# A mixture of experts and linear attention on one core: stores of eight row blocks in one DMA, SiLU read from PSUM, and a bias step at another place

## The diff under test

The outputs of four tiles (eight blocks of 128 rows) are put side by side in SBUF and stored by one DMA. The row order in `expert_out` changes with that, so the gather index is made by bit operations, and half of the output buffers share memory with `goh`. The gate part and the linear part of the w1 product go to different PSUM banks, each with its own semaphore. ScalarE applies SiLU to the gate part in PSUM, and VectorE caps SiLU's result in the product instead of the gate ahead of it; the linear part is capped by an operation of its own. ScalarE loads fewer table entries for each body. The addition of 1 to a half of b1, with the wait for b1's load, goes from the start of VectorE's program to the pause of the routing stage, after the first two sequences, and SyncE's store of b1 goes behind the spills of the first group.

```diff
-        gate_lin = pair("gate_lin", [P, 2, 2 * FT])
+        lin = pair("lin", [P, 2 * FT])
-        yo = pair("yo", [P, 2 * E], n=BUFS)
+        yos = [sb("yo", [P, 2 * BUFS * E])[:], goh[:, :, :].rearrange("p c n -> p (c n)")]
+        yo = [yos[q // BUFS][:, q % BUFS * 2 * E:(q % BUFS + 1) * 2 * E] for q in range(BODY)]
...
-            sp.wait_ge(bias_ready, 1)
-            sp.dma_start(b1_row, b1s[:]).then_inc(b1_kept, 16)
...
             with sp.Fori(0, GSEQ // 2) as i:
                 for u in range(2):
                     store_xc(i * 2 + u, u)
+            sp.wait_ge(bias_ready, 1)
+            sp.dma_start(b1_row, b1s[:]).then_inc(b1_kept, 16)
...
-            def store_rows(g, i, q):
+            def store_rows(g, i, b):
-                sp.wait_ge(y_ready, ready(i * BODY + (g * NT + q)))
-                sp.dma_start(yd[g][ds(i * (BODY * 2 * FT) + q * 2 * FT, 2 * FT), :].rearrange("(p s) e -> p (s e)", p=P),
-                             yo[q % BUFS][:]).then_inc(y_stored[q % BUFS], 16)
+                q = b * BUFS
+                sp.wait_ge(y_ready, ready(i * BODY + (g * NT + q + BUFS - 1)))
+                sp.dma_start(yd[g][ds(i * (BODY * 2 * FT) + q * 2 * FT, BUFS * 2 * FT), :].rearrange("(p s) e -> p (s e)", p=P),
+                             yos[b]).then_inc(y_stored[b], 16)
...
                     for q in range(BODY):
                         load_rows(g, i + 1, rows, q)
-                        store_rows(g, i, q)
+                        if q % BUFS == BUFS - 1:
+                            store_rows(g, i, q // BUFS)
...
             def swish(n, q):
-                act.wait_ge(up_ready, n + 1)
+                act.wait_ge(g_done, n + 1)
                 act.wait_ge(h_ready, since(n, 1))
-                act.activation(silu[q % 2][:], gate_lin[q % 2][:, 0, :], ACT.Silu, scale=ALPHA).then_inc(silu_ready, 1)
+                act.activation(silu[q % 2][:], GLB[q % 2][:, 0:2 * FT], ACT.Silu, scale=ALPHA).then_inc(silu_ready, 1)
...
-                at = experts(n, BODY + 2 * AHEAD)
+                out = experts(n, BODY)
+                second = seconds(n + 2 * AHEAD, BODY // 2 - (AHEAD // 2 if last else 0))
...
-                pe.wait_ge(up_ready, since(n, 1))
-                for h in range(2):
-                    for c in range(2):
-                        m = pe.matmul(GLB[q % 2][:, (2 * c + h) * FT:(2 * c + h + 1) * FT],
+                for c, (B, emptied, done) in enumerate(((GLB, silu_ready, g_done), (LNB, lin_ready, l_done))):
+                    pe.wait_ge(emptied, since(n, 1))
+                    for h in range(2):
+                        m = pe.matmul(B[q % 2][:, h * FT:(h + 1) * FT],
                                       wslot[q % BUFS][:, h * WROW + c * FF:h * WROW + (c + 1) * FF],
                                       xT[q % BUFS][:, h * FT:(h + 1) * FT], start=True, stop=True)
-                m.then_inc(up_done, 1)
+                    m.then_inc(done, 1)
...
-            dve.wait_ge(b1_loaded, 16)
-            TS(b1s[:, FF:], b1s[:, FF:], 1.0, None, ALU.add).then_inc(bias_ready, 1)
...
             def pause():
                 last_places(SLOTS - 1, SLOTS - 1)
                 scales(1)
+                dve.wait_ge(b1_loaded, 16)
+                TS(b1s[:, FF:], b1s[:, FF:], 1.0, None, ALU.add).then_inc(bias_ready, 1)
...
-                dve.wait_ge(up_done, n + 1)
-                dve.wait_ge(silu_ready, since(n, 1))
+                dve.wait_ge(l_done, n + 1)
                 dve.wait_ge(h_ready, since(n, 1))
-                TT(gate_lin[u][:, :, :], GLB[u].rearrange("p (c r) -> p c r", c=2),
-                   limit[:].unsqueeze(2).broadcast_to([P, 2, 2 * FT]), ALU.min).then_inc(up_ready, 1)
+                TS(lin[u][:], LNB[u][:, 0:2 * FT], 1.0 - LIMIT, 1.0 + LIMIT, ALU.max, ALU.min).then_inc(lin_ready, 1)
...
-                STT(hid[u][:], gate_lin[u][:, 1, :], 1.0 - LIMIT, silu[u][:], ALU.max, ALU.mult).then_inc(h_ready, 1)
+                STT(hid[u][:], silu[u][:], SILU_MAX, lin[u][:], ALU.min, ALU.mult).then_inc(h_ready, 1)
```

More of the change, by code:

```diff
@@ L12 @@
+import math
 from contextlib import ExitStack
@@ L48 @@
 LIMIT, ALPHA = 7.0, 1.702
+SILU_MAX = LIMIT * ALPHA / (1.0 + math.exp(-LIMIT * ALPHA))
 DEN_MIN = 1e-6 * float(D) ** 0.5
@@ L107, in build @@
         b1s = sb("b1s", [NE, 2 * FF])
-        limit = sb("limit", [P, 2])
         T = SEQS * TPS
@@ L125, in build @@
         ek = pair("ek", [P, 2, TPS * TOPK])
-        oh = pair("oh", [P, TPS * TOPK, NE])
+        ohs = sb("oh", [P, SLOTS * TPS * TOPK, NE])
+        oh = [ohs[:, u * TPS * TOPK:(u + 1) * TPS * TOPK, :] for u in range(SLOTS)]
         goh = sb("goh", [P, SLOTS * TPS * TOPK, NE])
@@ L144, in build @@
         gsum = sb("gsum", [P, T * TOPK])
+        line, spot_in, tile_in = (goh[:, i * 8:(i + 1) * 8, :].rearrange("p c n -> p (c n)").bitcast(I32) for i in range(3))
         ones_e = sb("ones_e", [P, NE])
@@ L179, in build @@
         TB, GB, CTB, RB = bank, [kvb[:, 0, :], kvb[:, 1, :]], bank4, [ob[:, 0, :], ob[:, 1, :]]
-        XTB, GLB, YB = bank, [kvb[:, 0, :], kvb[:, 1, :]], [ob[:, 0, :], ob[:, 1, :]]
-        WB = [*GLB, *bank4]
+        XTB, GLB, LNB, YB = bank, [kvb[:, 0, :], kvb[:, 1, :]], bank4, [ob[:, 0, :], ob[:, 1, :]]
+        WB = [*GLB, *LNB]
         QB, CB, AB = bank[0], bank[1], bank4
@@ L204, in build @@
         xs_loaded = [sem(f"xs_loaded{q}") for q in range(BODY)]
-        ft_done, xT_ready, w_ready, w2nd_ready, up_done = sems("ft_done xT_ready w_ready w2nd_ready up_done")
-        up_ready, silu_ready = sems("up_ready silu_ready")
+        ft_done, xT_ready, w_ready, w2nd_ready, g_done, l_done = sems("ft_done xT_ready w_ready w2nd_ready g_done l_done")
+        lin_ready, silu_ready = sems("lin_ready silu_ready")
         h_ready, y_done, y_ready = sems("h_ready y_done y_ready")
-        y_stored = [sem(f"y_stored{q}") for q in range(BUFS)]
+        y_stored = [sem(f"y_stored{b}") for b in range(2)]
         xc_loaded = [sem(f"xc_loaded{u}") for u in range(2)]
@@ L293, in _ @@
                     sp.sem_inc(landed, 16)
-            for q in range(BUFS):
-                sp.sem_inc(y_stored[q], 16)
+            for b in range(2):
+                sp.sem_inc(y_stored[b], 16)
             part = SEQS // XLOADS
@@ L363, in _ @@
                         load_rows(g, i + 1, rows, q)
-                        store_rows(g, i, q)
+                        if q % BUFS == BUFS - 1:
+                            store_rows(g, i, q // BUFS)
                 if g < GROUPS - 1:
-                    for q in range(BODY):
-                        store_rows(g, BODIES - 1, q)
+                    for b in range(2):
+                        store_rows(g, BODIES - 1, b)
             def load_xn(s, u):
@@ L388, in _ @@
                 load_combine(s, s)
-            for q in range(BODY):
-                store_rows(GROUPS - 1, BODIES - 1, q)
+            for b in range(2):
+                store_rows(GROUPS - 1, BODIES - 1, b)
             load_xn(2, 0)
@@ L426, in _ @@
                 if pair_of % (GSEQ // 2) == 0:
-                    for q in range(BUFS):
-                        pool.wait_ge(y_stored[q], 16 * (NT // BUFS * (g + 1) + 1))
+                    for b in range(2):
+                        pool.wait_ge(y_stored[b], 16 * (BODIES * (g + 1) + 1))
                 for k in range(TOPK):
@@ L536, in rows_in @@
                 act.wait_ge(ft_done, n + 1)
-                act.wait_ge(up_done, since(n, BUFS - 1))
+                act.wait_ge(l_done, since(n, BUFS - 1))
                 act.activation(xT[q % BUFS][:], XTB[q % 2][:, 0:2 * FT], ACT.Copy).then_inc(xT_ready, 1)
             def swish(n, q):
-                act.wait_ge(up_ready, n + 1)
+                act.wait_ge(g_done, n + 1)
                 act.wait_ge(h_ready, since(n, 1))
-                act.activation(silu[q % 2][:], gate_lin[q % 2][:, 0, :], ACT.Silu, scale=ALPHA).then_inc(silu_ready, 1)
+                act.activation(silu[q % 2][:], GLB[q % 2][:, 0:2 * FT], ACT.Silu, scale=ALPHA).then_inc(silu_ready, 1)
             def rows_out(n, q, es, stored):
                 act.wait_ge(y_done, n + 1)
-                act.wait_ge(y_stored[q % BUFS], stored)
+                if stored is not None:
+                    act.wait_ge(y_stored[q // BUFS], stored)
                 for h in range(2):
-                    m = act.activation(yo[q % BUFS][:, h * E:(h + 1) * E], YB[q % 2][:, h * E:(h + 1) * E], ACT.Copy,
+                    m = act.activation(yo[q][:, h * E:(h + 1) * E], YB[q % 2][:, h * E:(h + 1) * E], ACT.Copy,
                                        scale=xin[q][:, ds(es[h] + (h * ROW + E), 1)])
@@ L554, in experts, with seconds, buffer_free @@
             def experts(n, count):
-                at = table(etab[0:1, ds(n * 2, 2 * count)], mybir.EngineType.Activation, NE - 1)
-                return {i - AHEAD: at[2 * i:2 * i + 2] for i in range(count)}
```

(64 more changed lines are left out.)

## The computation

```python
xn = layernorm(x)
# attention: q, k, v = xn @ W_qkv.T; 16 heads of 8, features elu + 1, causal sums
# experts, for each of the 8192 rows:
t = rmsnorm(xn) * norm_scale
vals, idx = top_k(t @ gate_w.T + gate_b, 4)        # 4 of 32 experts
w = softmax(vals)
h1 = einsum('th,efh->tef', t, w1) + b1             # 2 x 128 columns for each expert
glu = minimum(h1[..., ::2], 7.0)
lin = clip(h1[..., 1::2], -7.0, 7.0)
h = glu * sigmoid(1.702 * glu) * (lin + 1.0)
ffn = xn + einsum('tef,ehf->th', h * combine, w2) + combine @ b2
out = xn + attention + ffn
```

## Baseline

| what | us |
| --- | --- |
| time, median of 3 runs | 900.7 |
| the profiled execution's own time | 898.91 |
| its span in the trace | 896.0 |
| busy in the span: PE / DVE / ACT / POOL | 690.2 / 685.1 / 402.2 / 625.2 |
| first and last scatter of GpSimd start (line 418, 256 of them, mean 987 ns) | 47.7, 380.3 |
| first gather starts (line 443) | 385.9 |
| SyncE issues the first row loads of group 1 | 385.23 |
| first matmul of line 753 in the chain that ended last (attention) | 551.6 |

### Its profile

How to read it: one execution, slowest core, us unless ns; L and a number is a source line. 1 busy time by engine, 2 the same in 40 slices (tenths; PEclk the granted TensorE clock), 3 DMA queues, 4 the chain that set the end, 5 groups by cost and what they waited for, 6 DMA issues and landing times.

```text
span 896.0 us, 19591 instructions
## 1 busy us (share of the span) xinstructions
PE 690.2 (77%) x4778; PEld 588.8 (66%) x4778; DVE 685.1 (76%) x1763; ACT 402.2 (45%) x1115; POOL 625.2 (70%) x516
## 2 busy tenths in 40 slices
PE   0324444700998988968888987999999999999996
PEld 0324343300887877867877876787878888887775
DVE  2789999970777777746777875788888888888885
ACT  0748788310776767746766767112112211111110
POOL 0067777777777777768888888888787887878200
PEclk9999999965999999979999999899999999999999
DMA  8512244522667677658878888233343333323200
GB/s 287 239 66 111 107 151 171 189 89 96 192 209 216 204 216 212 198 135 175 188 169 184 177 181 188 36 48 62 76 67 88 64 66 69 62 76 59 41 27 24
DMA packets 139031, 116.83 MB, mean 130 GB/s; under 512 B 18320, under 2 KB 127344, under 8 KB 138864
## 3 DMA queue, kind: packets, MB, share of 16 engines
q1 hardware_dynamic: 97008, 78.63, 29.7%
q0 software_dynamic: 41984, 37.78, 20.0%
HBM read 59.52 MB, written 56.82 MB: 130 GB/s over the span
## 4 chain that ended last, share of the span: by engine, by line
PE 41%; DVE 16%; issue 11%; SPq 9%; POOL 7%; DMA 6%; ACT 6%; DVEq 3%; ACTq 1%; POOLq 0%
PE bank L787 7%; POOL expert_rows L418 7%; PE ob L812 6%; PE kvb L715 5%; DMA xin<-expert_rows 5%; SPq L335 4%; PE bank L790 3%; DVE gate_lin L1146 3%; PE kvb L760 3%; PE bank L770 2%; SPq L244 2%; ACT xn L457 2%; PE ob L724 2%; PE bank L704 2%; PE ob L799 2%
## 5 line engine op out<-in xcount | busy, mean ns | idle before, releaser
L443 POOL DMA_INDIRECT xres<-expert_out,gidx x192 | 304.0, 1583 | 62.8 <-issue 58.2
L418 POOL DMA_INDIRECT expert_rows<-xr,sidx x256 | 252.8, 987 | 128.1 <-issue 80.5
L1146 DVE TENSOR_TENSOR gate_lin<-kvb,limit 128x512 f32<-128x512 f32 x160 | 110.7, 692 | 109.2 <-PE kvb L715 88.9
L715 PE MATMUL kvb<-xT,wslot 128*128 128x128 f32 x1280 | 175.3, 281 | 0.2
L715 PEld LDWEIGHTS kvb<-xT,wslot 128*128 128x128 f32 x1280 | 158.1, 194 | 4.3 <-issue 0.7
L724 PE MATMUL ob<-wslot,hid 128*128 128x128 f32 x640 | 107.5, 290 | 19.2 <-DVE hid L1155 17.0
L704 PE MATMUL bank<-cst,xin 128*128 128x128 f32 x320 | 66.3, 290 | 60.9 <-issue 40.0
L1216 DVE TENSOR_TENSOR xr<-bank,xr 128x512 f32<-128x512 f32 x128 | 87.3, 682 | 29.7 <-PE bank L787 29.2
L724 PEld LDWEIGHTS ob<-wslot,hid 128*128 128x128 f32 x640 | 83.7, 190 | 33.4 <-DVE hid L1155 32.3
L550 ACT ACTIVATE yo<-ob,xin 128x128 f32<-128x128 f32 x320 | 97.7, 356 | 3.1 <-PE ob L724 2.0
L544 ACT ACTIVATE silu<-gate_lin 128x256 f32<-128x256 f32 x160 | 66.6, 416 | 68.8 <-DVE gate_lin L1146 67.2
(11 more groups left out here) (160 smaller groups left out, 1181.9 us busy)
## 6 DMA issues: line engine op xcount, KB each, us to landing
xin<-expert_rows SPq DMA_DIRECT2D x320, 80.0 KB
expert_out<-yo SPq DMA_DIRECT2D x160, 128.0 KB
W<-weights SPq DMA_DIRECT2D x1, 6144.0 KB, 18.0
expert_rows<-zeros SPq DMA_DIRECT2D x66, 80.0 KB, 17.3
spill<-xc SPq DMA_DIRECT2D x16, 320.0 KB, 2.3
expert_rows<-xr,sidx POOLq DMA_INDIRECT x256, 2.3
xc<-spill SPq DMA_DIRECT2D x16, 256.0 KB, 3.2
out<-xr SPq DMA_DIRECT2D x16, 256.0 KB, 3.3
```

Of the source, the lines that this page charges most:

```text
L418: pool.indirect_dma_start(out=xs[g][:, :], out_offset=bass.IndirectOffsetOnAxis(ap=sidx[:, n:n + 1], axis=0), in_=row(s * TPS + t, 0, ROW) ...
L443: pool.indirect_dma_start(out=xres[:, (s * TPS + t) * E:(s * TPS + t + 1) * E], out_offset=None, in_=yd[g][:, :], in_offset=where, compute ...
L715: m = pe.matmul(GLB[q % 2][:, (2 * c + h) * FT:(2 * c + h + 1) * FT], wslot[q % BUFS][:, h * WROW + c * FF:h * WROW + (c + 1) * FF], xT[q ...
L1146: TT(gate_lin[u][:, :, :], GLB[u].rearrange("p (c r) -> p c r", c=2), limit[:].unsqueeze(2).broadcast_to([P, 2, 2 * FT]), ALU.min).then_in ...
```

## Measured

The edit cost 3.0% of the run time.

The kernel after the change takes 927.5 us (median of 4 runs, 926.3 to 931.3), the one before 900.9 us beside it: a ratio of 1.030 (95% interval 1.027 to 1.033). 879 us was forecast.

A forecast was written before the change was run, and what follows sets the result against it. The prediction took the opening's wait for b1 and group 1's bodies to carry the end, with TensorE bounding those bodies after the change. Its sum was 900.7 - 9 - 13 = 879 us, range 869 to 889.

The forecast's parts named there:

- TensorE then bounds: In group 1's bodies, TensorE's weight loads and transposes were to set the pace, at 14.0 us a body.
- about 1 us of stall: In group 1's bodies, this much waiting was to stay at VectorE's register loads, putting a body at 15.2 us.
- Group 0's tiles: Any gain beyond the scatters' 9 us would be lost waiting for the last scatter; group 1's loads start near 376 us.
- The opening: At the kernel's start, without VectorE's wait for b1, measuring, routing and GpSimd's scatters were to come 9 us earlier.
- 10 bodies save 15 us, of which I count 13: Group 1's body was to fall from 16.7 to 15.2 us, with 13 us counted because of denser DMA traffic.
- It ends no wait any more: In group 1, SyncE's 18 issues a body instead of 24 free some 3.4 us, so its stream holds nothing up.
- The way to slower that was named: A 512 KB store delays row loads about 2 us, twice in each of 20 bodies: +20, about 912 us; slower 0.04.

## Review

### Why the prediction was wrong

The prediction was 879 us, a gain of 22, and the time became 927.5 us, a loss of 27. **The main cause is a strided load of registers on ScalarE**. The change replaces one load of 24 table entries that lie side by side by a load of 16 and a load of 4 entries with a stride of 4. The strided one takes 2.8 to 3.1 us at the start of each body of eight tiles, in ScalarE's own instruction stream, and ScalarE stands still for 3.8 to 4.2 us there where it waited 1.1 to 1.5 us before. With only this load put back to one contiguous piece the kernel took 884.2 us; with only the two loads of the change put into the kernel before, that one took 946.2 us in place of 901.4. With a second load of eight entries side by side it took 883.3 us, so it is the stride that costs and not the second load.

- **The step that failed.** "TensorE then bounds", with "about 1 us of stall" left "at VectorE's register loads", a body of 15.2 us. The sum had no term for ScalarE's own register loads, though the diff shows them changed, and gave no reason for leaving them out. With the strided load the bodies of group 0 grew from 16.0 to 18.4 us. The kernel with the contiguous load has 15.9 us in group 0, and in group 1 five bodies between SyncE's table loads at 433.65 and 510.17 us, 15.3 us each. That is the forecast's figure, but not by its way, and so in part luck: from 420 to 520 us only 19% of the chain of waits lies on TensorE, and it runs through a row load in every body and through ScalarE's contiguous table load of 1.5 to 1.6 us in most.
- **Why it is more than the load's length.** A contiguous load for ScalarE had been there before, and its 1.5 to 1.8 us ran beside a stall of VectorE by its own load of 1.2 us. The 2.6 us on top starve TensorE, which in one such stretch is busy for 2.95 of 4.70 us, and behind it TensorE's granted clock stands at 0.50 for some 3 us. From 400 to 520 us its mean was 0.92 with the strided load and 1.00 with the contiguous one.
- **Group 0's tiles.** Group 1 was to wait for the last scatter of GpSimd, so that whatever group 0's tiles gain beyond it is lost. Half right. They gain nothing, but they can lose: when they grew by 21 us they ended long after the last scatter (370.1 us), and group 1 started at 395.6 us. They had been at the edge: in the kernel before, the chain enters group 1 through group 0's last store at 383.33 us and not through the last scatter at 380.3, and with the bias step alone moved, group 1 started 6.9 us earlier although the scatters ended 9.3 us earlier.
- **The opening.** VectorE's wait for b1 was to go, and routing to move forward by 9 us. Right in mechanism and size: measuring starts at 8.7 us in place of 18.4, the last scatter 10 us earlier. With only this step moved in the kernel before, the time fell by 7.6 us, of the 9 in the sum.
- **Group 1, "10 bodies save 15 us, of which I count 13".** Oversized, even without the strided load: group 1 went from 166.2 to 159.1 us, 7 us. The 16.7 us for a body before was one interval; six bodies from 431.43 to 529.31 us average 16.3, so a body of 15.3 us saves 1.0 us and not 1.5.
- **"It ends no wait any more."** This was forecast of SyncE's stream, with six DMA issues fewer a body. It failed: in the kernel with the contiguous load SyncE's table load is on the chain in five of the six bodies that start from 433.65 to 510.17 us. Nor is there a gain: with each tile stored by its own DMA again the kernel with the contiguous load took 886.3 us, against 884.2 with the large stores, within the runs' spread (881.5 to 887.6 and 882.1 to 889.9). SyncE's table load grew from 1.2 to 1.9 us with large stores, which takes back part of the issues that were saved.
- **The way to slower that was named** was a large store holding back the row loads for about 2 us, twice in each of 20 bodies, half of it hidden. By these terms that is 40 us and not the 20 that were added, so 932 us and not 912. That 932 is near the measured 927.5 is chance, as it isn't what happened: the kernel with the large stores and the contiguous load is 17 us faster than before.

The sum with the cause in it, by the traces: the start -10.9 us, group 0 -0.4, group 1 -7.1, attention +1.1 give 878.7 us for the kernel with the contiguous load; the strided load adds 44.7 us of span, 21.2 of it in group 0, 22.7 in group 1, and the rest in the start and in attention. That is 923.4 us, the span of the kernel after.

Not settled: how the 7 us of group 1 divide between the split of SiLU and the linear part and the large stores, and whether a strided load pays by entries or by the stretch it spans.

### What to carry to other kernels

A load of registers from SBUF is time of the engine's own instruction stream, and its cost goes by how the entries lie, and not by their number alone: load a contiguous piece that has more than is needed and pick from it. Where a diff changes such a load on an engine whose work every tile needs, find the present one in the chain of waits (here ACTq with the line of the load) and give it a term of its own. A stage that ends close to another event that the next stage waits for is no free room: its gains are lost there, but its losses show in full.

### What the runs showed of the hardware

ScalarE's contiguous loads in the bodies took mostly 0.55 us for 8 entries, 1.0 to 1.3 for 16 and 1.5 to 1.8 for 24, about 0.07 us for each (single ones took up to 2.3 us). The strided ones took mostly 1.1 to 1.2 us for 2 entries and 2.8 to 3.4 for 4, so 0.6 to 0.85 us for each. The Trainium skill, Runtime: NRT & Kernel Launch, Instruction fetch mechanics, gives about 200 ns for each register of a load from HBM. These loads are from SBUF, and the runs show a third of that for contiguous entries and three to four times as much with a stride; for them the measured numbers decide.

SyncE's load of 16 entries took 1.2 us with stores of 128 KB and 1.9 us with stores of 512 KB in the same stream (medians); why was not tried.
